# Linear attention stage: sine-and-cosine features replaced by squared sines of angle differences, with one value product in four on GpSimd

### What is the reference?

```python
q = (hidden_states @ Wq.T + bq).reshape(b, s, H, D).transpose(0, 2, 1, 3)     # H 16, D 16
k = (hidden_states @ Wk.T + bk).reshape(b, s, HKV, D).transpose(0, 2, 1, 3)   # HKV 8
v = (hidden_states @ Wv.T + bv).reshape(b, s, HKV, D).transpose(0, 2, 1, 3)
...
q = q * cos + _rotate_half(q) * sin
k = k * cos + _rotate_half(k) * sin
k = jnp.repeat(k, rep, axis=1)
v = jnp.repeat(v, rep, axis=1)
# _softmax_kernel: x / max(norm, 1e-6), p = x @ R.T (8 angles), [sin(p), cos(p)] / sqrt(16)
qp = _softmax_kernel(q, rand_matrix)
kp = _softmax_kernel(k, rand_matrix)
kv = jnp.einsum('bhsf,bhsd->bsfd', kp, v)
out = jnp.einsum('bhsf,bsfd->bhsd', qp, kv)
out = out.reshape(b, s, HID)
return out @ Wo.T + bo
```

### Which lines change?

The sum over features of sin·sin + cos·cos is the sum of cos(difference), and cos(d) = 1 - 2 sin²(d/2). The new stage keeps one angle in turns for each feature. GpSimd subtracts key angles from query angles (8 x 16 x 8 = 1024 differences for each token instead of 2048 products); ScalarE takes the sine and then the square; TensorE adds 8 features for two tiles at a time with identity matmuls, after a matmul that puts in -4. VectorE reads these sums from PSUM and multiplies them by the values, which are now stored feature-major. In each block the third tile's product is made by GpSimd from a copy of the sums; VectorE reduces all 16. The swapped projections are gone: sine goes into a second small matmul. The Newton step of the norms moves to GpSimd, the output bias too. The reordering after the trip through memory is done block by block as soon as a block is back, and so are the transposes and the split in high and low parts; the output projection runs at the end with four PSUM banks. The orders of work of all engines are written out by hand. On the host the layout of the weights changes.

```diff
+        def order(engine, copy, b, c):
+            i = slice(c * (LD // KC), (c + 1) * (LD // KC))
+            engine.wait_ge(back, 16 * b + 16)
+            if b:
+                engine.wait_ge(z_turned, KC * (b - 1) + c + 1)
+            return copy(zz[:, :, i, :], z[:, i, :, :].rearrange("p i h d -> p h i d"))
...
+                if b == 0:
+                    sp.wait_ge(turned, NU * NB)
+                    sp.wait_ge(mid_made, NU * NB)
+                else:
+                    sp.wait_ge(ordered_first, b)
+                    sp.wait_ge(ordered_second, b)
+                sp.dma_start(z[:, :, :, :].rearrange("p i h d -> p (i h d)"),
                              scratch[b * TB:(b + 1) * TB, :].rearrange("(j i) n -> j (i n)", i=LD)).then_inc(back, 16)
...
+            def scales(b):
+                t = of_block(b)
+                pool.wait_ge(inverse_ready, b + 1)
+                after(pool.tensor_tensor(fix[:, t, :, :], root[:, t, :, :], root[:, t, :, :], ALU.mult))
+                after(pool.tensor_tensor(fix[:, t, :, :], fix[:, t, :, :], norms[:, t, :, :], ALU.mult))
+                after(pool.tensor_scalar(fix[:, t, :, :], fix[:, t, :, :], -0.5 / (2 * math.pi), 1.5 / (2 * math.pi),
+                                         ALU.mult, ALU.add))
+                pool.tensor_tensor(root[:, t, :, :], root[:, t, :, :], fix[:, t, :, :], ALU.mult).then_inc(scale_ready, 1)
+            def differences(t):
+                n = t // 2
+                if n >= DB:
+                    pool.wait_ge(sums_made, n - DB + 1)
+                keys = angle[:, t, 2, :].rearrange("p (e k) -> p e k", e=LE).unsqueeze(2).broadcast_to([P, LE, HT, LKV])
+                for u in range(2):
+                    queries = angle[:, t, u, :].rearrange("p (e h) -> p e h", e=LE).unsqueeze(3).broadcast_to([P, LE, HT, LKV])
+                    ins = pool.tensor_tensor(diff[n % DB][:, t % 2, u, :, :, :], queries, keys, ALU.subtract)
+                ins.then_inc(diff_ready, 1)
+            def products(b):
+                pool.wait_ge(pool_stored, b + 1)
+                if b:
+                    pool.wait_ge(o_ready, TPB * b)
+                pool.tensor_tensor(
+                    pool_outs[:, :, :, :],
+                    pool_sums[:, :].rearrange("p (h k) -> p h k", h=LH).unsqueeze(2).broadcast_to([P, LH, LD, LKV]),
+                    v[:, b * TPB + 2, :].rearrange("p (d k) -> p d k", d=LD).unsqueeze(1).broadcast_to([P, LH, LD, LKV]),
+                    ALU.mult).then_inc(pool_ready, 1)
...
+            for b in range(NB):
+                scales(b)
+                pool.wait_ge(angle_ready, b + 1)
+                for t in range(b * TPB, (b + 1) * TPB):
+                    differences(t)
+                if b:
+                    products(b - 1)
+            products(NB - 1)
...
-            def multiply(t):
-                pool.wait_ge(feat_ready, t // TPB + 1)
-                if t >= 2:
-                    pool.wait_ge(att_made, t - 1)
-                f = feat[:, t, :, :, :].rearrange("p h s e -> p h (s e)")
-                pool.tensor_tensor(pairs[t % 2][:, :, :, :].rearrange("p f h k -> p h k f"),
-                                   f[:, 0:LH, :].unsqueeze(2).broadcast_to([P, LH, LKV, LF]),
-                                   f[:, LH:NHD, :].unsqueeze(1).broadcast_to([P, LH, LKV, LF]),
-                                   ALU.mult).then_inc(pairs_ready, 1)
-            for n in range(len(units)):
-                pool.wait_ge(turned, n + 1)
-                if n >= 2:
-                    pool.wait_ge(mid_made, n - 1)
-                pool.tensor_tensor(rot[n % 2][:, :], by_cos[n % 2][:, :], by_sin[n % 2][:, :], ALU.add).then_inc(rotated, 1)
-                if n >= SUM_AFTER - 1:
-                    multiply(n - (SUM_AFTER - 1))
-            for t in range(len(units) - (SUM_AFTER - 1), NT):
-                multiply(t)
...
+            for b in range(NB):
+                x = S.x[:, of_block(b), :]
+                pool.tensor_tensor(x, x, bo[:, :].unsqueeze(1).broadcast_to([P, TPB, DM]), ALU.add).then_inc(bo_added, 1)
...
-            def add_pairs(t):
-                pe.wait_ge(pairs_ready, t + 1)
-                if t:
-                    pe.wait_ge(att_stored, t)
-                for f in range(LF):
-                    mm = pe.matmul(att_ps[:, :, :].rearrange("p h k -> p (h k)"), S.ident[:, :],
-                                   pairs[t % 2][:, f, :, :].rearrange("p h k -> p (h k)"), start=(f == 0), stop=(f == LF - 1))
-                mm.then_inc(att_made, 1)
...
+            def add_squares(n):
+                pe.wait_ge(square_ready, 2 * n + 2)
+                if n >= 2:
+                    pe.wait_ge(outs_ready, (n - 1) // 2 * 3 + (n - 1) % 2 * 2)
+                pe.matmul(of_pair(n), one[:, :], offset[:, :], start=True, stop=False)
+                for e in range(LE):
+                    mm = pe.matmul(of_pair(n).rearrange("p (t u n) -> p t u n", t=2, u=2), S.ident[:, :],
+                                   diff[n % DB][:, :, :, e, :, :].rearrange("p t u h k -> p t u (h k)"),
+                                   start=False, stop=(e == LE - 1))
+                mm.then_inc(sums_made, 1)
+            def turn_rows(b):
+                for c in range(KC):
+                    pe.wait_ge((ordered_first, ordered_second)[c], b + 1)
+                    if b:
+                        pe.wait_ge(z_lo, KC * b - (KC - 1 - c))
+                    for h in range(LH):
+                        mm = pe.transpose(straight[c][:, h * ROWS:(h + 1) * ROWS],
+                                          zz[:, h, c * (LD // KC):(c + 1) * (LD // KC), :].rearrange("p i d -> p (i d)"),
+                                          S.ident[0:ROWS, 0:ROWS])
+                    mm.then_inc(z_turned, 1)
...
+            project(0), project(1), middle(0), project(2), middle(1), middle(2)
+            values(0, 0), project(3), values(0, 1), project(4), middle(3)
+            values(1, 0), project(5), middle(4), middle(5), add_squares(0)
+            project(6), values(1, 1)
+            project(7), values(2, 0), middle(6)
+            project(8), add_squares(1), middle(7)
+            project(9), values(2, 1), middle(8), add_squares(2)
+            project(10), values(3, 0), middle(9)
+            project(11), add_squares(3), middle(10), middle(11), values(3, 1)
+            add_squares(4), add_squares(5)
+            add_squares(6), turn_rows(0)
+            add_squares(7), turn_rows(1)
+            turn_rows(2), turn_rows(3)
             pe.wait_ge(wo_ready, 1)
             pe.wait_ge(v_stored, 2 * NB)
-            def turn_head(h):
-                if h >= 2:
-                    pe.wait_ge(z_lo, h - 1)
-                for c in range(KC):
-                    mm = pe.transpose(zt[h % 2][:, c * P:(c + 1) * P], zz[:, h, c * P:(c + 1) * P], S.ident[:, :])
-                mm.then_inc(z_turned, 1)
-            turn_head(0)
+            pe.wait_ge(mid_used, NB)
+            pe.wait_ge(z_lo, KC * NB)
             for h in range(LH):
-                if h + 1 < LH:
-                    turn_head(h + 1)
-                pe.wait_ge(z_lo, h + 1)
-                if h >= 2:
-                    pe.wait_ge(y_added, h - 1)
+                if h >= 4:
+                    pe.wait_ge(y_added, h - 3)
                 for c in range(KC):
                     for k, (a, ww) in enumerate(((zh, woh), (zh, wol), (zl, woh))):
-                        mm = pe.matmul(zs[h % 2][:, 0:DM], a[h % 2][:, c, :], ww[:, c, :],
+                        mm = pe.matmul(ys[h % 4][:, 0:DM], a[:, c, h * P:(h + 1) * P], ww[:, c, :],
                                        start=(c == 0 and k == 0), stop=(c == KC - 1 and k == 2))
                 mm.then_inc(y_made, 1)
...
+            def sines(n):
+                for t in range(2):
+                    act.wait_ge(diff_ready, 2 * n + t + 1)
+                    d = diff[n % DB][:, t, :, :, :, :].rearrange("p u e h k -> p (u e h k)")
+                    act.activation(d, d, ACT.Sin, scale=HALF_TURN).then_inc(sine_ready, 1)
+                for t in range(2):
+                    act.wait_ge(sine_ready, 2 * n + t + 1)
+                    d = diff[n % DB][:, t, :, :, :, :].rearrange("p u e h k -> p (u e h k)")
+                    act.activation(d, d, ACT.Square).then_inc(square_ready, 1)
+            def rows_hi(b):
+                for c in range(KC):
+                    act.wait_ge(z_turned, KC * b + c + 1)
+                    act.activation(rows_of(zh, c, b), straight[c][:, :].rearrange("p (h r) -> p h r", h=LH),
+                                   ACT.Copy).then_inc(z_hi, 1)
...
+            def store_sums(b):
+                act.wait_ge(sums_made, 2 * b + 2)
+                if b:
+                    act.wait_ge(pool_ready, b)
+                act.activation(pool_sums[:, :], of_pair(1)[:, 0:LH * LKV], ACT.Copy).then_inc(pool_stored, 1)
+            def by_head(b, c):
```

(117 more changed lines are left out.)

288 lines of the change are left out of this document (96 added, 192 removed).

### Where does the old version spend its time?

The page is one execution under the profiler, slowest core; times in us unless marked ns, Lnnn a source line. Parts: engine busy times, 40 slices in busy tenths (PEclk is TensorE's granted clock), DMA queues, the critical chain, the costliest instruction groups (busy, mean ns, idle before and its releaser), DMA issues. The chain is left out here.

```text
span 3018.8 us, 39933 instructions
## 1 busy us (share of the span) xinstructions
PE 2769.6 (92%) x14368; PEld 1831.2 (61%) x14368; DVE 2143.4 (71%) x2743; ACT 1606.2 (53%) x2203; POOL 1277.8 (42%) x890
## 2 busy tenths in 40 slices
PE   5999999999999999999999997999997854899999
PEld 3455554554554555555555544798886844688888
DVE  6667666666666666667667676985666798896665
ACT  5766766766667666666676664432222210432222
POOL 3433333433433433433433332485553455366554
PEclk9999999999999999999999999999999977999999
DMA  4889789889889889889888885243331001153322
GB/s 120 154 158 168 149 161 164 148 160 162 153 157 162 155 156 163 154 156 163 153 156 162 146 156 111 78 113 77 92 80 61 1 21 35 36 131 77 96 76 80
DMA packets 1099055, 370.13 MB, mean 123 GB/s; under 512 B 1069680, under 2 KB 1081200, under 8 KB 1092848
## 3 DMA queue, kind: packets, MB, share of 16 engines
q1 hardware_dynamic: 1098864, 367.71, 62.3%
HBM read 94.47 MB, written 4.72 MB: 33 GB/s over the span
## 5 line engine op out<-in xcount | busy, mean ns | idle before, releaser
L417 POOL TENSOR_TENSOR a_exponentials_lo<-a_exponentials,a_exponentials_hi 128x1024 f16<-128x1024 f32 x128 | 273.3, 2136 | 1144.6 <-ACT a_exponentials_hi L638 1144.6
L638 ACT ACTIVATE a_exponentials_hi<-a_exponentials 128x2048 f16<-128x2048 f32 x256 | 488.8, 1909 | 9.6 <-ACT a_exponentials L628 2.3
L716 DVE TENSOR_REDUCE a_halfmax<-a_scores_front 128x1 f32<-128x1024 f32 x256 | 312.7, 1221 | 206.9 <-PE a_scores_front L465 189.7
L628 ACT ACTIVATE a_exponentials<-a_scores_front,a_negmax 128x1024 f32<-128x1024 f32 x256 | 284.2, 1110 | 209.2 <-DVE a_negmax L721 209.2
L716 DVE TENSOR_REDUCE a_halfmax<-a_scores_back 128x1 f32<-128x1024 f32 x256 | 313.4, 1224 | 109.5 <-PE a_scores_back L465 101.0
L473 PE MATMUL a_out<-a_turned_hi,a_values_hi 128*128 128x512 f16 x1008 | 383.3, 380 | 0.0
L473 PE MATMUL a_out<-a_turned_hi,a_values_lo 128*128 128x512 f16 x1008 | 382.0, 379 | 0.0
L1054 POOL TENSOR_TENSOR mr_e_inner_lo<-mr_e_inner,mr_e_inner_hi 128x512 fp32r<-128x512 f32 x160 | 219.2, 1370 | 236.8 <-ACT mr_e_inner_hi L1284 236.8
L1114 PE MATMUL mr_banks<-normed_hi,mr_e_w_hi 128*128 128x512 f32 x768 | 303.1, 395 | 1.4 <-ACT mr_weights_by_expert L1273 1.4
L1114 PE MATMUL mr_banks<-normed_lo,mr_e_w_hi 128*128 128x512 f32 x768 | 301.7, 393 | 0.0
L1114 PE MATMUL mr_banks<-normed_hi,mr_e_w_lo 128*128 128x512 f32 x768 | 299.9, 390 | 0.0
(11 more groups left out here) (291 smaller groups left out, 6261.4 us busy)
## 6 DMA issues: line engine op xcount, KB each, us to landing
mr_weights_by_feature<-weights_by_expert SPq DMA_DIRECT2D x30, 768.0 KB, 6.9
mr_e_raw<-in_experts_w SPq DMA_DIRECT2D x48, 384.0 KB, 3.3
mr_weights_by_feature<-weights_by_expert SPq DMA_DIRECT2D x28, 512.0 KB, 7.7
mr_weights_by_feature<-weights_by_expert SPq DMA_DIRECT2D x38, 256.0 KB, 5.2
a_codes<-in_wqkv_codes SPq DMA_DIRECT2D x16, 385.5 KB, 4.4
a_scales<-in_wqkv_scales SPq DMA_DIRECT2D x16, 384.0 KB, 4.4
a_turned_hi<-a_exponentials_hi SPq DMA_TRANSPOSE x256, 4.6
a_turned_lo<-a_exponentials_lo SPq DMA_TRANSPOSE x256, 5.0
```

Source lines behind the costliest of these rows:

```text
L417: pool.tensor_tensor(El[t][:, 0:HALF], E[t][:, 0:HALF], Eh[t][:, 0:HALF], ALU.subtract)
L628: act.activation(E[t % 2][:, keys], half_of(t, half), ACT.Exp, bias=negmax[:, t:t + 1], scale=SCALE, accum_out=rowsum[qq][:, t, half:half ...
L638: act.activation(Eh[t % 2][:, :], E[t % 2][:, :], ACT.Copy).then_inc(e_hi, 1)
L716: dve.tensor_reduce(halfmax[:, t, half:half + 1], half_of(t, half), AX.X, ALU.max).then_inc(half_ready, 1)
```

### What were the times without the change?

| what | value |
|---|---|
| time, median of 3 runs | 3021.16 us (3020.48 to 3023.97) |
| time of the profiled execution | 3020.84 us |
| span of the profiled execution | 3018.8 us |
| TensorE busy | 2769.6 us (92%) |
| VectorE busy | 2143.4 us (71%) |
| ScalarE busy | 1606.2 us (53%) |
| GpSimd busy | 1277.8 us (42%) |
| mean granted TensorE clock | 0.977 |

### What was predicted before the run?

The prediction took VectorE to pace the linear stage: 49 us saved on products plus 25 us on passes and waits, less 10 us of new waiting, gives 64 us off 3021, so 2957 us, range 2932 to 2985 us.

### Did it help?

The edit saved 2.4% of the run time.

| | before | after |
|---|---|---|
| time, median | 3021.83 us (4 runs, 3020.48 to 3023.97) | 2951.22 us (4 runs, 2945.39 to 2953.23) |
| ratio to before | 1 | 0.9763, 95% interval 0.9746 to 0.9779 |
| span of the profiled execution | 3018.8 us | 2951.3 us |
| VectorE / GpSimd busy, whole program | 2143.4 / 1277.8 us | 2039.7 / 1228.6 us |

A forecast was written before the change was run, and what follows sets the result against it.

The forecast's parts named there:

- its largest term: Linear stage, VectorE's value products: twelve from PSUM at 2.4 us each, four moved to GpSimd, saving 49 us.
- Two other terms: Linear stage: perhaps 25 us saved by Newton steps, fewer passes and fewer waits; some 10 us added by VectorE waiting.
- VectorE sets the pace: Linear stage, first instruction after the norm to last reduce: VectorE paces these 217 us, 78 us of them value products.
- The value products save 49 us of VectorE: Linear stage: four of 16 products leave VectorE, twelve read PSUM at 2.4 us each, 29 us, saving 49 us.
- Taking turns with GpSimd: Linear stage: VectorE's two-input SBUF operations seem to alternate with GpSimd's 6.1 us pair products, so value products average 4.88 us.
- 25 us for fewer passes, Newton steps and fewer waits together: VectorE in the linear stage: Newton steps, wrapping to one turn in fewer passes, fewer waits behind GpSimd; perhaps 25 us saved.
- Waits at the longer chain, 10 us: Linear stage, angles to first product: a longer chain makes VectorE wait there and at block ends, some 10 us added.
- GpSimd no longer paces anything: Linear stage: GpSimd falls to some 49 us of pair work plus four products of about 6 us, 73 us in all.
- The tail stays at 31 us: Behind the last reduce: memory trip stays, reordering is mostly early, output projection waits for all of it; left at 31 us.
- The pairs of tiles do overlap: Linear stage: three difference buffers and two banks of sums let the eight pairs of tiles overlap.
- The way to a slower kernel: Rival: eight tile pairs run without overlap, 208 us behind a 50 us start, time 3062 us; little weight, slower 0.03.

### Why was the prediction right, and where its terms were off?

The prediction was 2957 us with a range of 2932 to 2985 us; the measured median is 2951.2 us, 70.6 us less than before. It named the right engine, and its largest term had the right size. Two other terms were too small, each by a similar amount and with opposite signs, so that it is luck that the sum for the stage came out within 1 us.

**The main cause.** VectorE paced the stage, and it lost 93 of its 192 busy us between the norm and the last reduce. By an estimate from the means and the shortest times of its instructions, 53 of the 93 us were waits for GpSimd inside VectorE's instructions, 21 us came from reading the values at a step of 64 bytes, 9 us are the four products that went to GpSimd, and some 10 us are passes that are gone.

**VectorE sets the pace: confirmed for the kernel before.** It was busy for 192 of the 217 us between the norm and the last reduce. With no change to the pair work, but value products that read PSUM for ten of 16 tiles and values stored feature-major (the eight key heads of a feature side by side), the time fell by 29.6 us (ratio 0.9898, interval 0.9882 to 0.9915), and the time from one tile to the next at the end of the stage fell from 7.9 to 4.7 us. VectorE's busy time fell by 33 us there, and its idle time stayed near 25 us. It holds only as long as nothing else is put in the way: with all 16 products reading PSUM, but the sums of the first six tiles in one bank, VectorE lost 46 busy us and the time fell by only 15 us (ratio 0.9952, interval 0.9935 to 0.9968), since TensorE waited 51 us for that bank.

**The value products save 49 us of VectorE: right in size, with a part of the reason missing.** They fell from 78.1 to 27.4 us, 50.7 us. The estimate of 2.4 us a product from a 1024-element addition with a PSUM operand (1.22 us) was close to the 2.29 us measured. But the prediction laid the old 4.88 us to turns with GpSimd, and they are only a part. The 50.7 us are three things: 20 us of turns inside the old 4.88 us ((4.88 - 3.61) x 16); 21 us because the product alone takes 2.28 us and not 3.61 us ((3.61 - 2.28) x 16), which comes from storing the values so that the eight key heads lie side by side instead of 64 bytes apart (with the sums back in SBUF the product still took 2.28 us when GpSimd was idle); and 9 us for the four products that went to GpSimd.

**Taking turns with GpSimd: the largest part, and larger than the prediction had it.** The prediction saw the turns in the products, and put down 25 us for fewer passes, Newton steps and fewer waits together; VectorE's remaining work fell by 42 us. It missed how long small operations waited: a multiplication of 96 elements averaged 2.38 us where its shortest took 0.26 us, and two passes over 768 elements averaged 3.06 us where they need 0.96 us, because half of them had started under a pair product of 4.5 us. Such waits in five small lines make 33 us, those in the products 20 us, 53 of VectorE's 192 busy us. The runs bear it out. With only half of the pair products and their matmuls (8 features left out) and VectorE's program unchanged, the time fell by 31 us (ratio 0.9897, interval 0.9881 to 0.9914), VectorE's busy time in the stage by 30 us, and its idle time stayed at 25 us. With the new kernel's sums copied to SBUF first, so that VectorE's products have two SBUF operands again, products of VectorE went from 2.29 to 2.89 us, those of GpSimd from 4.53 to 6.08 us, and the time rose by 8.7 us, a part of which is the copies.

The Trainium skill has this as a rule, in "SBUF — State Buffer", section "SBUF: two separate sides": GpSimd and VectorE share a port pair by an exclusive lock, VectorE takes it in a 2-port performance mode or, against a GpSimd operation that reads SBUF, with two SBUF inputs, and whoever starts second waits for the whole instruction. The traces agree for the value products, with the values in the new order: with two SBUF operands they averaged 2.89 us and reached 4.92 us, and with one operand in PSUM they stayed at 2.29 us while GpSimd made nine products without a pause.

**Where the 70.6 us come from.** In the kernel before, products that read PSUM in the last ten tiles, feature-major values and halved pair work together take off 49.6 us (2971.0 us). Putting the one product in four that GpSimd makes back on VectorE in the new kernel adds 10.8 us (2962.0 us), with some reduces moved up and a lower TensorE clock in it. Some 10 us are left, and they are the net of several things that no run took alone: the passes that are gone (one multiply-add by 2 pi less, no clamp, the Newton step on GpSimd), some 22 us of waits that still stood in VectorE's instructions in the 2971.0 us run, and the norm ahead of the stage, 3.5 us shorter, where one small VectorE operation had waited 3.9 us behind GpSimd's split of weights; against them, the longer idle time of VectorE. Adding runs in two frames is an argument, not a measurement.

**Waits at the longer chain, 10 us: too small.** VectorE's idle time in the stage went from 25 to 53 us, 28 us more. The largest waits are for the norms from TensorE (11.0 us) and for the sums (17.5 us). So the two errors, 19 us too little work taken away (17 us of them outside the products) and 18 us too little waiting added, cancelled, and the stage up to the last reduce shrank by 65 us where 64 us were forecast in all.

**GpSimd no longer paces anything: right, its size was too large.** Differences and its own products took 51 us in place of the forecast 73 us, since both had been priced at means that contained turns: a product of GpSimd takes 4.53 us and not 6.1 us.

**The tail stays at 31 us: nearly.** It takes 29.9 us. The output projection's first result is added 16.8 us behind the last reduce in place of 13.2 us, but the rest then takes 12.8 us in place of 17.7 us, since it needs no turning of its own.

**The pairs of tiles do overlap.** The way to a slower kernel, 26 us for each of eight pairs in sequence, did not come up: from the first product (2370.9 us) to the last reduce (2479.3 us) a pair takes 13.5 us.

### What carries over to other kernels?

When VectorE and GpSimd both work on SBUF tensors, compare each group's mean with its shortest: a small operation whose mean is several times its minimum may be waiting inside its busy time, and the timeline shows for what. An operand in PSUM and a shorter GpSimd instruction both helped here, without less work for VectorE. Store a broadcast operand in the order in which it is read; here that was over a third of each product (3.61 to 2.28 us) for no work on the chip. And an engine that is idle a third of a stage does not take extra work for free when that work stands in its queue ahead of what starts the next chain: four products of 2.3 us, with some reduces moved up and a lower TensorE clock, cost 10.8 us.

### What was not expected of the hardware?

- A VectorE product of 2048 fp32 elements took 3.61 us with one operand read at a step of 64 bytes, and 2.28 us with the same operand contiguous, whether the other operand was in SBUF or in PSUM. The Trainium skill's "SBUF — State Buffer", section "Door 1: The DMA port swizzle", says in its note on SBUF cachelines that each access that crosses to a new 16-byte line pays a penalty. A step of 64 bytes is such a case, and the traces agree in direction, at 0.65 us per 1000 elements.
- The turns also hold up operations with one tensor operand: a rounding of 768 elements took 0.56 us alone and 1.50 us where it began during a GpSimd addition, and a maximum over 96 elements 0.21 us alone and 3.70 us once. Both are from the kernel before, each with the GpSimd instruction that it waited for. So two tensor operands in SBUF are not the only case; what makes these wait was not tested.

```profile
2368.94 4.54 POOL L1612 TENSOR_TENSOR l_pair_products<-l_features 128x2048 f32<-128x2048 f32 x1 [1.26 <-ACT l_features L1740]
...
2369.85 3.70 DVE L1798 TENSOR_SCALAR l_square_norm<-l_square_norm 128x96 f32<-128x96 f32 x1 [3.20 <-ACT l_square_norm L1723]
...
2427.96 1.50 POOL L1621 TENSOR_TENSOR l_rotated<-l_by_cos,l_by_sin 128x512 f32<-128x512 f32 x1 [9.05 <-DVE l_by_sin L1841]
2428.38 1.50 DVE L1817 TENSOR_SCALAR l_turns<-l_turns 128x768 f32<-128x768 f32 x1
```

- The granted TensorE clock in this stage is a mean of stretches at the full level (2.4 GHz, where a matmul of 512 columns follows the last after 0.23 us) and at the half level (1.2 GHz, 0.43 us). The mean was 0.84 before, 0.79 after, and 0.72 with all products on VectorE, where the same 656 instructions of TensorE took 6.7 us longer. Why less was granted there was not tested. Matmuls at the full and then at the half level, kernel after:

```profile
2408.37 0.40 PE L1674 MATMUL l_straight<-normed_hi,l_w_lo 128*128 128x512 f32 x1
2408.60 0.40 PE L1674 MATMUL l_straight<-normed_hi,l_w_hi 128*128 128x512 f32 x1
...
2418.99 0.63 PE L1674 MATMUL l_straight<-normed_lo,l_w_hi 128*128 128x512 f32 x1
2419.41 0.63 PE L1674 MATMUL l_straight<-normed_hi,l_w_lo 128*128 128x512 f32 x1
```
